# Router and layer norms: the inverse root as exp(-log/2) with a Newton step, activation tables loaded by hand

## Chip, cores and metric

One core of a Trainium2 chip. The metric is the device time of one execution of the program in microseconds (us); the median of the runs counts. The core's engines are TensorE (PE; PEld is its weight load), VectorE (DVE), ScalarE (ACT), GpSimd (POOL) and SyncE (SP), each with a queue of its own that is worked off in program order; they wait for each other through semaphores.

## What is computed

`x` holds 2 x 2048 rows of 128 floats. The reference does four layers on it, each added to `x`:

```
x = x + window_attention(layernorm(x))     # 16 heads of 64, rope, each row sees its 128-row block band
x = x + moe(layernorm(x))                  # 8 experts, top 2 of a softmax, 128 -> 512 -> 128, gelu(tanh)
x = x + full_attention(layernorm(x), W)    # one head of 128, scores of triu, softmax over the row
x = x + moe(layernorm(x))                  # the same experts again
layernorm(x) = (x - mean) / sqrt(var + 1e-5)
```

All of it is float32. Each row needs four inverse roots 1/sqrt(var + 1e-5), one per layer norm; all that the change touches is how these are worked out, and which table of functions ScalarE holds when.

## The kernel before

`x` stays in SBUF as 8 super-blocks of 4 tiles of 128 rows. The stages follow each other, each a block with a program for every engine:

- `norm_stage` 0 (L235 ff., 0 to 27 us): loads `x`, and normalises and transposes it. The rows come in spans of 4, 12 and 16 tiles. For each span DVE works out mean and variance + eps (L266 to L282, `tmp[:, 5]`), ACT takes the square root (L315), DVE the reciprocal (L286) and then (x - mean) * rstd (L292), and PE transposes (L335).
- `window_stage` (27 to 726 us): 64 units u = (super-block sb, chunk c of two heads), each of two halves p. PE issues projections (L699, L713), scores (L727), transposes of the probabilities (L736), values (L750), the transposition of the row sums (L757) and the output projection (L767). ACT takes the exponentials (L858, four instructions per half), copies the transposed probabilities (L867), adds the biases of q and k (L873, L880) and copies the spread sums (L894). DVE masks the scores and takes maxima (L938), does the rope (L946, L948), keeps v (L955), inverts the sums (L960), multiplies them in (L967) and adds the output to `x` (L974). POOL does the second half of the rope (L1064, L1074) and adds the output's bias to `x` (L1058).
- `tail_stage` (726 to 756 us): the routing of the last super-block, with nothing beside it.
- `expert_stage` 1 (756 to 909 us): rows gathered by expert, PE L1258, L1267 and L1285, gelu on ACT (L1304), scatter on POOL (L1244).
- `norm_stage` 2 (909 to 946 us): fetches and adds the experts' outputs (L219) and normalises as above.
- `full_stage` (946 to 1245 us): 2 batches of 40 pieces, with scores (PE L1487), copy (ACT L1564), maxima (DVE L1641 to L1648), exponentials (ACT L1571, L1574), transposes (PE L1496), values (PE L1505) and finish (DVE L1656 to L1672).
- `expert_stage` 3 (1245 to 1387 us), then the outputs are added and stored (to 1412 us).

Routing a super-block is laced into the attentions by the class `Router` (L373 ff.), 7 times in the window stage, once in the tail, 8 times in the full stage. Its steps stand at fixed places, written by hand, of the work of the next super-block: statistics (DVE L404 to L415, variance in `tmp[:, 5]`) at half (c, p) = (1, 1), root (ACT L419) and normalise (DVE L423 the reciprocal, L428 four tiles) at (2, 0), the transposition of the normed rows (PE L436) at (2, 1), copied by ACT (L441), logits (PE L446) at (3, 1), exponentials (ACT L460), and then the choice, the counts and the scatter to the experts (POOL L532, L540). In the full stage they go by pieces after the super-block's end: root at 0, normalise at 1, L436 at 2. In a half's program for DVE, maxima and rope come first, then `normalise(u - 1)` (L967), and the router's steps last; L428 stands there behind L967, and the next half's maxima (L938) behind L428.

ACT's functions lie in table sets: Sqrt in one, Exp in another, gelu(tanh) in a third. Wherever a function's set differs from the one that is loaded, the compiler puts in a table load (ACT_TABLE_LOAD), so a root in the middle of the attention has one ahead of it and one behind it, ahead of the next Exp.

A DVE step that needs the result of the one ahead of it waits for a semaphore that this one raises (`Chain.link`: L62 ff.), and so does the first instruction behind a step that was linked. The two lines at the heart:

```
nc.scalar.activation(tmp[:, 0, :], tmp[:, 5, :], ACT.Sqrt).then_inc(S["std"], 1)   # L419
self.link(nc.vector.reciprocal(rstd, tmp[:, 0, :]))                                 # L423
```

Of the kernel before, what the change touches and what calls it, by code (L numbers as in the profile page):

```python
# [9 lines left out]
ALU = mybir.AluOpType  # L10
ACT = mybir.ActivationFunctionType
# [33 lines left out]
START = 1  # L45
# [18 lines left out]
class Chain:  # L64
# [16 lines left out]
    def link(self, ins):  # L81
        self.mark(ins)
        self.wait()

def uses(k):
# [136 lines left out]
def norm_stage(nc, sems, tag, s, first=False, collect=False):  # L223

    with ExitStack() as ctx:  # L230
        m = Memory(nc, ctx)
        SPANS, XBUF = [(0, 1), (1, 4), (4, NSB)], 4
        stats = m.sb(f"stats{tag}", [P, TILES, 6])
        mean = m.sb(f"mean{tag}", [P, TILES])
        rstd = m.sb(f"rstd{tag}", [P, TILES])  # L235
        tmp = m.sb(f"tmp{tag}", [P, 6, TILES])
        tp = m.psum(f"tp{tag}", [P, 2, SB])
        S = s.signals[f"norm{tag}"]
        xn = m.sb(f"xn{tag}", [P, XBUF, SB_TILES, P])
        if collect:  # L240
            got = m.sb(f"got{tag}", [P, TOPK, TILES, P])
        block = ctx.enter_context(nc.Block())

        def tiles(i):
            return slice(i * SB_TILES, (i + 1) * SB_TILES)

        def span(n):
            return slice(SPANS[n][0] * SB_TILES, SPANS[n][1] * SB_TILES)

        def normalised(i):  # L250
            return xn[:, i % XBUF, :, :]

        if collect:
            @block.sync
            def _(sp):
                fetch_outputs(sp, s, got, range(0, NSB, 2))

        @block.vector
        def _(dve):
            ch = Chain(dve, S["chain"])  # L260

            def statistics(n):
                for i in range(*SPANS[n]):
                    r = tiles(i)
                    if first:
                        dve.wait_ge(s.s_x[x_parts(i)], 16 * X_PARTS[x_parts(i)])  # L266
                    if collect:
                        combine(nc, ch, s, got, i, 1)
                    for t in range(r.start, r.stop):
                        ins = nc.vector.bn_stats(stats[:, t, :], s.x[:, t, :])  # L270
                ch.link(ins)
                r = span(n)
                me, mo, ve, vo = (stats[:, r, k] for k in (1, 4, 2, 5))
                ch.mark(nc.vector.tensor_tensor(tmp[:, 0, r], me, mo, ALU.add))
                ch.mark(nc.vector.tensor_tensor(tmp[:, 1, r], me, mo, ALU.subtract))
                ch.link(nc.vector.tensor_tensor(tmp[:, 2, r], ve, vo, ALU.add))
                ch.mark(nc.vector.tensor_scalar(mean[:, r], tmp[:, 0, r], 0.5, None, ALU.mult))
                ch.link(nc.vector.scalar_tensor_tensor(tmp[:, 3, r], tmp[:, 1, r], 0.25, tmp[:, 1, r],
                                                       ALU.mult, ALU.mult))
                ch.link(nc.vector.scalar_tensor_tensor(tmp[:, 4, r], tmp[:, 2, r], 1.0 / HID, tmp[:, 3, r],  # L280
                                                       ALU.mult, ALU.add))
                nc.vector.tensor_scalar(tmp[:, 5, r], tmp[:, 4, r], EPS, None, ALU.add).then_inc(S["var"], 1)  # L282

            def normalise(n):
                dve.wait_ge(S["std"], START + n + 1)
                ch.link(nc.vector.reciprocal(rstd[:, span(n)], tmp[:, 0, span(n)]))  # L286
                for i in range(*SPANS[n]):
                    if i >= XBUF:
                        dve.wait_ge(S["tp"], START + i - XBUF + 1)
                    for k in range(SB_TILES):  # L290
                        t = i * SB_TILES + k
                        ins = nc.vector.tensor_scalar(normalised(i)[:, k, :], s.x[:, t, :], mean[:, t:t + 1],  # L292
                                                      rstd[:, t:t + 1], ALU.subtract, ALU.mult)
                    ins.then_inc(S["xn"], 1)

            for n in range(len(SPANS) + 1):
                if n < len(SPANS):
                    statistics(n)
                if n > 0:
                    normalise(n - 1)  # L300
                if first and n == 1:
                    for k, (w, high, low) in enumerate(((s.wq, s.wqh, s.wql), (s.wk, s.wkh, s.wkl))):
                        dve.wait_ge(S["high"], START + k + 1)
                        nc.vector.tensor_tensor(low[:, :, :], w[:, :, :], high[:, :, :].bitcast(F32), ALU.subtract)

        @block.scalar
        def _(act):
            if first:
                load_on_act(act, s)
            if collect:  # L310
                fetch_outputs(act, s, got, range(1, NSB, 2))
            for n in range(len(SPANS) + 1):
                if n < len(SPANS):
                    act.wait_ge(S["var"], START + n + 1)
                    nc.scalar.activation(tmp[:, 0, span(n)], tmp[:, 5, span(n)], ACT.Sqrt).then_inc(S["std"], 1)  # L315
                if first and n == 0:
                    act.wait_ge(s.s_wqk, 32)
                    for w, high in ((s.wq, s.wqh), (s.wk, s.wkh)):
                        nc.scalar.copy(high[:, :, :], w[:, :, :]).then_inc(S["high"], 1)
                if n > 0:  # L320
                    for i in range(*SPANS[n - 1]):
                        act.wait_ge(S["tp"], START + i + 1)
                        nc.scalar.copy(s.xT[:, i * SB:(i + 1) * SB], tp[:, i % 2, :]).then_inc(S["xT"], 1)

        @block.tensor
        def _(pe):
            if first:
                first_values(pe, s, AT_ONCE)
            pe.wait_ge(s.s_const, CONSTS)
            for i in range(NSB):  # L330
                pe.wait_ge(S["xn"], START + i + 1)
                if i >= 2:
                    pe.wait_ge(S["xT"], START + i - 1)
                for t in range(SB_TILES):
                    ins = nc.tensor.transpose(tp[:, i % 2, t * P:(t + 1) * P], normalised(i)[:, t, :], s.ident[:, :])  # L335
                ins.then_inc(S["tp"], 1)

        if first:
            @block.sync
            def _(sp):  # L340
                load_on_sp(sp, s)
                first_values(sp, s, [stage for stage in s.signals if stage not in ("norm0", *AT_ONCE)])

            @block.gpsimd
            def _(pool):
                window_constants(nc, pool, s)

class Router:

    LINKS = 30

    def __init__(self, nc, m, s, tag, bufs, primed):
        self.nc, self.s, self.S, self.nth, self.bufs, self.primed = nc, s, s.signals[f"norm{tag}"], tag // 2, bufs, primed
# [60 lines left out]

    def root(self, act, g):
        act.wait_ge(self.S["var"], START + g + 1)
        self.nc.scalar.activation(self.tmp[:, 0, :], self.tmp[:, 5, :], ACT.Sqrt).then_inc(self.S["std"], 1)  # L419

    def normalise(self, dve, g):
        self.hold(dve, self.S["std"], START + g + 1)
        self.link(self.nc.vector.reciprocal(self.rstd[:, :], self.tmp[:, 0, :]))  # L423
        if self.primed or g >= self.bufs:
            self.hold(dve, self.put[self.buf(g)],
                      16 * self.primed + 16 * TOPK * SB_TILES * (g // self.bufs if isinstance(g, int) else g))
        for t in range(SB_TILES):
            ins = self.nc.vector.tensor_scalar(  # L428
                self.xw[:, self.buf(g), 0, t, 0:HID], self.tile(g, t),
                self.mean[:, t:t + 1], self.rstd[:, t:t + 1], ALU.subtract, ALU.mult)  # L430
        ins.then_inc(self.S["xn"], 1)
# [150 lines left out]
def tail_stage(nc, sems, s, rt):  # L582

    with ExitStack() as ctx:
# [33 lines left out]

        @block.scalar
        def _(act):  # L620
            rt.root(act, g)
            rt.read(act, g, tp[:, :])
            rt.exponentials(act, g)
            act.wait_ge(s.s_late, 64)
            for e in range(EXPERTS):
                nc.scalar.copy(s.w1h[:, e, :], s.w1[:, e, :]).then_inc(S["high"], 1)
# [15 lines left out]
def window_stage(nc, sems, s, rt):  # L642
# [3 lines left out]
    with ExitStack() as ctx:  # L646
# [206 lines left out]
        def _(act):  # L853
# [36 lines left out]
            def read_sums(u):  # L890
# [2 lines left out]
                    act.wait_ge(S["norm"], START + u)  # L893
                nc.scalar.copy(rT[:, :], even).then_inc(S["r_sb"], 1)  # L894

            act.wait_ge(s.s_small, 16 * s.n_small)
            high_x(0)
            for v in range(2):
# [243 lines left out]
def expert_stage(nc, sems, tag, s, result=None):  # L1142
# [5 lines left out]
    with ExitStack() as ctx:  # L1148
# [147 lines left out]
        def _(act):  # L1296
# [10 lines left out]
            def body(jj, k, expert_of):  # L1307
# [4 lines left out]
                if not outside(jj, k, 1):  # L1312
# [2 lines left out]
                        act.wait_ge(S["y"], START + j)  # L1315
                    gelu(j + 1, k + 1, e)

            e = expert(act, 0)
            read(0, 0)
            read(1, 1)  # L1320
# [67 lines left out]
def full_stage(nc, sems, s):  # L1388
# [6 lines left out]
    with ExitStack() as ctx:  # L1395
# [142 lines left out]
        def _(act):  # L1538
            def route(b, g):
# [4 lines left out]
                for j in at(b, g, TURN):  # L1544
                    rt.read(act, j, bank(g))

            for b in range(BATCH):
                for a in range(8):
                    act.wait_ge(S["proj"], START + 12 * b + a + 1)
# [293 lines left out]
```

## Time and profile before

| | us |
|---|---|
| median of 3 runs | 1412.03 |
| lowest and highest run | 1408.63 and 1413.19 |
| the profiled execution's own time | 1413.85 |
| its span in the trace | 1412.1 |

PE is busy for 83% of the span, DVE for 72%, ACT for 63%, POOL for 51%. A row of a timeline is: start in us, duration in us (of all instructions of a group of equal ones in a row), engine, line, operation, the tile written <- the tiles read, shape, number of instructions, and in brackets the idle time of the engine just before with what ended it. A row of the view by line is: line, engine, operation, tiles, number | busy time and mean ns of one | idle time just before, with its releasers. [...]

### The profile page before, as it was taken

To read this page: it belongs to the slowest core of one execution; us is meant where nothing else is said; L and a number is where in the kernel's file an instruction comes from. 1 tells how busy PE (TensorE), PEld (TensorE's weight loads), DVE (VectorE), ACT (ScalarE), POOL (GpSimd) and SP (SyncE) were. 2 spreads that over 40 slices of the span, in tenths; PEclk is the share of its full clock that TensorE was granted. 3 is DMA by queue.
4 is the path that set the end of the run, shared out by engine and by line. 5 is a ranking of instruction groups with operands and counts; after the bars stand their busy time and mean duration, and the time that the engine had idled before them with its cause. 6 is when DMAs were issued, how large, how long until landed. Compare 5 with 4: busy or idle time off the path is not lost. (4 is left out here: it accounts for less than half of the span.)

```text
span 1412.1 us, 31428 instructions
## 1 busy us (share of the span) xinstructions
PE 1176.0 (83%) x9572; PEld 1002.8 (71%) x9572; DVE 1011.9 (72%) x3622; ACT 883.8 (63%) x2277; POOL 724.4 (51%) x793
## 2 busy tenths in 40 slices
PE   3899999999999999999954999439878887269992
PEld 2688777887878878777844999326665666269992
DVE  7577787877878777787835766377786878646674
ACT  2688878777787787878743555227765666235551
POOL 2766667686675867767523565300022213526662
PEclk9999999999999999999976999759998899679996
DMA  8999999200000000000031222210000000112225
GB/s 246 185 186 180 183 182 177 35 16 2 9 9 1 17 1 15 3 4 15 2 135 52 79 70 68 87 49 1 1 16 16 18 14 20 38 54 72 77 67 183
DMA packets 116433, 91.37 MB, mean 65 GB/s; under 512 B 8827, under 2 KB 105102, under 8 KB 116032
## 3 DMA queue, kind: packets, MB, share of 16 engines
q1 hardware_dynamic: 103072, 66.86, 24.5%
q0 software_dynamic: 9120, 16.94, 3.6%
q10 hardware_dynamic: 4096, 5.80, 1.1%
q8 instruction: 71, 1.16, 0.4%
q14 instruction: 74, 0.61, 0.2%
HBM read 30.08 MB, written 61.37 MB: 65 GB/s over the span
## 5 line engine op out<-in xcount | busy, mean ns | idle before, releaser
L858 ACT ACTIVATE sc<-sc,mx 128x256 f32<-128x256 f32 x512 | 253.9, 499 | 12.6 <-DVE mx L938 12.5
L1244 POOL DMA_INDIRECT yt<-yo,xt x156 | 162.6, 1042 | 140.8 <-DVE yo L1349 112.5
L938 DVE CUSTOM_DVE_ANT_0 sc<-ps,masks 128x256 f32<-128x256 f32 x512 | 186.6, 420 | 51.5 <-PE ps L727 45.0
L1064 POOL TENSOR_TENSOR rot<-rot,sin 128x512 f32<-128x512 f32 x128 | 163.0, 1273 | 116.6 <-DVE rot L946 115.0
L867 ACT COPY pT<-pt 128x512 f32<-128x512 f32 x256 | 139.1, 589 | 114.6 <-PE pt L736 113.0
L540 POOL DMA_INDIRECT xg<-r_xw,r_slot x128 | 126.9, 992 | 160.8 <-DVE r_slot L517 128.4
L1304 ACT ACTIVATE hT<-ph,b 128x256 f32<-128x256 f32 x312 | 122.3, 476 | 89.0 <-PE ph L1267 89.0
L736 PE MATMUL pt<-ident,sc 128*128 128x128 f32 x1024 | 145.8, 284 | 26.6 <-ACT rT L894 12.5
L736 PEld LDWEIGHTS pt<-ident,sc 128*128 128x128 f32 x1024 | 111.2, 143 | 73.5 <-issue 55.7
L1285 PE MATMUL py<-w2s,hT 128*128 128x128 f32 x1248 | 152.5, 276 | 0.7 <-ACT hT L1304 0.5
L1285 PEld LDWEIGHTS py<-w2s,hT 128*128 128x128 f32 x1248 | 146.2, 192 | 1.5 <-ACT hT L1304 1.5
L727 PE MATMUL ps<-K,Q 64*128 64x256 f32 x1024 | 145.3, 402 | 2.1 <-DVE mx L938 2.1
L750 PE MATMUL po<-pT,V 128*64 128x128 f32 x2048 | 140.3, 279 | 0.0
L1267 PE MATMUL ph<-xh,w1s 128*128 128x256 f32 x624 | 134.8, 299 | 0.0
L750 PEld LDWEIGHTS po<-pT,V 128*64 128x64 f32 x2048 | 109.5, 137 | 14.9 <-issue 1.8
L727 PEld LDWEIGHTS ps<-K,Q 64*128 64x128 f32 x1024 | 88.3, 186 | 30.2 <-issue 20.7
L1267 PEld LDWEIGHTS ph<-xh,w1s 128*128 128x128 f32 x624 | 105.4, 196 | 0.0
L858 ACT ACTIVATION_READ_ACCUMULATOR sc<-sc,mx 128x1 f32 x512 | 97.3, 190 | 0.0
L1505 PEld LDWEIGHTS bpo<-bV,bpT 128*128 128x128 f32 x544 | 78.0, 206 | 25.0 <-issue 21.4
L946 DVE STREAM_SHUFFLE rot<-lin 128x512 f32<-128x512 f32 x128 | 93.8, 733 | 0.0
L1267 PE MATMUL ph<-xl,w1s 128*128 128x256 f32 x312 | 89.8, 288 | 0.0
L1074 POOL TENSOR_TENSOR K<-turned,rot 128x512 f32<-128x512 f32 x64 | 81.9, 1280 | 5.0
(239 smaller groups left out, 2589.0 us busy)
## 6 DMA issues: line engine op xcount, KB each, us to landing
xg<-zeros SPq DMA_DIRECT2D x76, 520.0 KB, 12.0
xt<-xg SPq DMA_DIRECT2D x78, 130.0 KB, 2.1
got<-yt SPq DMA_DIRECT2D x8, 512.0 KB, 8.2
got<-yt ACTq DMA_DIRECT2D x8, 512.0 KB, 8.8
yt<-yo,xt POOLq DMA_INDIRECT x156, 2.3
xg<-r_xw,r_slot POOLq DMA_INDIRECT x128, 2.3
w<-in_w SPq DMA_DIRECT2D x1, 2048.0 KB, 8.9
out_x<-x SPq DMA_DIRECT2D x8, 256.0 KB, 4.9
```

The lines of the kernel that those rows point to most:

```text
L540: self.nc.gpsimd.indirect_dma_start(out=rows, out_offset=bass.IndirectOffsetOnAxis(ap=self.slot[:, self.buf(g), r, t:t + 1], axis=0), in_= ...
L727: ins = nc.tensor.matmul(ps[:, h, (b % 2) * 2 * P:(b % 2 + 1) * 2 * P], Q[r, c % QBUF, b * P:(b + 1) * P], K[r, c, b * P:(b + 2) * P], sta ...
L736: ins = nc.tensor.transpose(pt[:, b % 2, h, kb, :], sc[:, b, h, kb * P:(kb + 1) * P], s.ident[:, :])
L750: ins = nc.tensor.matmul(po[h * HD:(h + 1) * HD, c % 2, b * P:(b + 1) * P], V[:, c, b + kb, h, :], pT[:, b % 2, h, kb, :], start=(kb == 0) ...
L858: nc.scalar.activation(sc[:, b, h, :], sc[:, b, h, :], ACT.Exp, scale=-1.0, bias=mx[:, b, h:h + 1], accum_out=ls[:, c % 2, b, h:h + 1]).th ...
L867: nc.scalar.copy(pT[:, b % 2, :, :, :], pt[:, b % 2, :, :, :]).then_inc(S["pt"], 1)
L938: nc.vector.tensor_tensor_reduce(sc[:, b, h, :], ps[:, h, (b % 2) * 2 * P:(b % 2 + 1) * 2 * P], masks[:, 0 if first else 1, :], -float(HD) ...
L1064: ch.mark(nc.gpsimd.tensor_tensor(rot[:, which, :], rot[:, which, :], s.sin[:, pos(v // CHUNKS)], ALU.mult))
L1244: nc.gpsimd.indirect_dma_start(out=s.yt, out_offset=bass.IndirectOffsetOnAxis(ap=xt[:, k, r, HID:HID + 1].bitcast(U32), axis=0), in_=yo[:, ...
L1267: ins = nc.tensor.matmul(ph[:, k % 2, i, :], w[a], x[:, k % 2, :], start=(n == 0), stop=(n == 2))
L1285: ins = nc.tensor.matmul(py[:, k % 2, r * P:(r + 1) * P], hT[:, k % 2, i, r * P:(r + 1) * P], w2s[:, k % 2, i, :], start=(i == 0), stop=(i ...
L1304: nc.scalar.activation(hT[:, k % 2, i, :], ph[:, k % 2, i, :], ACT.Gelu_apprx_tanh, bias=s.b1[:, bass.ds(e * HCHUNKS + i, 1)]).then_inc(S[ ...
```

## The change

ACT works out exp(-0.5 * ln(var + eps)), which is the inverse root itself, into the place of the root; Ln and Exp are taken from one table set (number 6). DVE does a Newton step on it, y * (1.5 - 0.5 * var * y * y), in three instructions that wait for each other, in the reciprocal's place.
```diff
--- before.py
+++ after.py
@@ -81,6 +81,28 @@
     def link(self, ins):
         self.mark(ins)
         self.wait()
+
+
+EXP_LN, GELU = 6, 11
+
+
+def functions(nc, which):
+
+    nc.scalar.add_instruction(mybir.InstLoadActFuncSet(act_func_set_id=which, name=nc.get_next_instruction_name()))
+
+
+def inverse_root(nc, act, of, tmp, signal, done):
+
+    nc.scalar.activation(tmp, of, ACT.Ln).then_inc(signal, 1)
+    act.wait_ge(signal, done - 1)
+    nc.scalar.activation(tmp, tmp, ACT.Exp, scale=-0.5).then_inc(signal, 1)
+
+
+def refine(nc, link, out, y, of, t1, t2):
+
+    link(nc.vector.scalar_tensor_tensor(t1, y, -0.5, of, ALU.mult, ALU.mult))
+    link(nc.vector.tensor_tensor(t2, t1, y, ALU.mult))
+    link(nc.vector.scalar_tensor_tensor(out, t2, 1.5, y, ALU.add, ALU.mult))
 
 
 def uses(k):
@@ -282,8 +304,9 @@
                 nc.vector.tensor_scalar(tmp[:, 5, r], tmp[:, 4, r], EPS, None, ALU.add).then_inc(S["var"], 1)
 
             def normalise(n):
-                dve.wait_ge(S["std"], START + n + 1)
-                ch.link(nc.vector.reciprocal(rstd[:, span(n)], tmp[:, 0, span(n)]))
+                dve.wait_ge(S["std"], START + 2 * n + 2)
+                r = span(n)
+                refine(nc, ch.link, rstd[:, r], tmp[:, 0, r], tmp[:, 5, r], tmp[:, 1, r], tmp[:, 2, r])
                 for i in range(*SPANS[n]):
                     if i >= XBUF:
                         dve.wait_ge(S["tp"], START + i - XBUF + 1)
@@ -309,10 +332,11 @@
                 load_on_act(act, s)
             if collect:
                 fetch_outputs(act, s, got, range(1, NSB, 2))
+            functions(nc, EXP_LN)
             for n in range(len(SPANS) + 1):
                 if n < len(SPANS):
                     act.wait_ge(S["var"], START + n + 1)
-                    nc.scalar.activation(tmp[:, 0, span(n)], tmp[:, 5, span(n)], ACT.Sqrt).then_inc(S["std"], 1)
+                    inverse_root(nc, act, tmp[:, 5, span(n)], tmp[:, 0, span(n)], S["std"], START + 2 * n + 2)
                 if first and n == 0:
                     act.wait_ge(s.s_wqk, 32)
                     for w, high in ((s.wq, s.wqh), (s.wk, s.wkh)):
@@ -349,7 +373,7 @@
 class Router:
 
 
-    LINKS = 30
+    LINKS = 32
 
     def __init__(self, nc, m, s, tag, bufs, primed):
         self.nc, self.s, self.S, self.nth, self.bufs, self.primed = nc, s, s.signals[f"norm{tag}"], tag // 2, bufs, primed
@@ -416,11 +440,12 @@
 
     def root(self, act, g):
         act.wait_ge(self.S["var"], START + g + 1)
-        self.nc.scalar.activation(self.tmp[:, 0, :], self.tmp[:, 5, :], ACT.Sqrt).then_inc(self.S["std"], 1)
+        inverse_root(self.nc, act, self.tmp[:, 5, :], self.tmp[:, 0, :], self.S["std"], START + 2 * g + 2)
 
     def normalise(self, dve, g):
-        self.hold(dve, self.S["std"], START + g + 1)
-        self.link(self.nc.vector.reciprocal(self.rstd[:, :], self.tmp[:, 0, :]))
+        self.hold(dve, self.S["std"], START + 2 * g + 2)
+        refine(self.nc, self.link, self.rstd[:, :], self.tmp[:, 0, :], self.tmp[:, 5, :], self.tmp[:, 1, :],
+               self.tmp[:, 2, :])
         if self.primed or g >= self.bufs:
             self.hold(dve, self.put[self.buf(g)],
                       16 * self.primed + 16 * TOPK * SB_TILES * (g // self.bufs if isinstance(g, int) else g))
@@ -618,6 +643,7 @@
 
         @block.scalar
         def _(act):
+            functions(nc, EXP_LN)
             rt.root(act, g)
             rt.read(act, g, tp[:, :])
             rt.exponentials(act, g)
@@ -893,6 +919,7 @@
                     act.wait_ge(S["norm"], START + u)
                 nc.scalar.copy(rT[:, :], even).then_inc(S["r_sb"], 1)
 
+            functions(nc, EXP_LN)
             act.wait_ge(s.s_small, 16 * s.n_small)
             high_x(0)
             for v in range(2):
@@ -1315,6 +1342,7 @@
                         act.wait_ge(S["y"], START + j)
                     gelu(j + 1, k + 1, e)
 
+            functions(nc, GELU)
             e = expert(act, 0)
             read(0, 0)
             read(1, 1)
@@ -1544,6 +1572,7 @@
                 for j in at(b, g, TURN):
                     rt.read(act, j, bank(g))
 
+            functions(nc, EXP_LN)
             for b in range(BATCH):
                 for a in range(8):
                     act.wait_ge(S["proj"], START + 12 * b + a + 1)
```

## Rows read from the trace of the kernel before

**Rows 1.** The windows by stage: the window stage and the full stage (busy time of each engine, PEclk).

```profile
27.20:726.00 698.80, 660.78 (x5888) 546.67 (x5888) 531.23 (x1959) 540.17 (x1516) 479.50 (x536) 0.98 0.39 65
...
946.00:1245.00 299.00, 220.35 (x1262) 168.74 (x1262) 215.04 (x809) 167.24 (x330) 68.89 (x74) 0.87 0.05 15
```

**Rows 2.** The view by line: loads of the root's table; PE's transposes; the normed rows' transposes.

```profile
L736 PE MATMUL pt<-ident,sc 128*128 128x128 f32 x1024 | 145.8, 284 | 26.6 <-ACT rT L894 12.5 <-issue 7.3 <-ACT sc L858 6.1
...
L419 ACT ACT_TABLE_LOAD x16 | 20.5, 1283 | 7.2 <-PEq L646 6.9
...
L436 PE MATMUL bpt<-ident,r_xw 128*128 128x128 f32 x32 | 7.0, 358 | 6.1 <-DVE r_xw L428 6.1
```

**Rows 3.** The timeline of one routed super-block in the window stage (406 to 415 us).

```profile
406.89 1.28 ACT L419 ACT_TABLE_LOAD   x1
...
409.25 0.68 DVE L955 COPY V<-pt 128x512 f32<-128x512 f32 x1
...
410.13 1.26 POOL L1074 TENSOR_TENSOR Q<-turned,rot 128x512 f32<-128x512 f32 x1
...
411.32 0.66 PE L736 MATMUL pt<-ident,sc 128*128 128x128 f32 x4 [1.75 <-ACT rT L894]
...
411.36 1.27 POOL L1058 TENSOR_TENSOR x<-x,bo 128x512 f32<-128x512 f32 x1
...
411.39 0.69 DVE L967 TENSOR_TENSOR oT<-po,rT 128x512 f32<-128x512 f32 x1 [1.46 <-ACT rT L894]
...
412.00 0.17 DVE L423 RECIPROCAL r_rstd<-r_tmp 128x4 f32<-128x4 f32 x1
...
412.20 1.27 DVE L428 TENSOR_SCALAR r_xw<-x,r_mean,r_rstd 128x128 f32<-128x128 f32 x4
...
414.46 0.60 PE L436 MATMUL pt<-ident,r_xw 128*128 128x128 f32 x4
```

**Rows 4.** The same timeline at the last of the seven (668 us), POOL and DVE.

```profile
667.91 1.27 POOL L1058 TENSOR_TENSOR x<-x,bo 128x512 f32<-128x512 f32 x1
...
668.58 1.46 DVE L428 TENSOR_SCALAR r_xw<-x,r_mean,r_rstd 128x128 f32<-128x128 f32 x4
```

**Rows 5.** One line's instructions: L409, a DVE step with two SBUF inputs, 16 times.

```profile
L409 DVE TENSOR_TENSOR r_tmp<-r_stats x16: 165/166/1295, 146.9 to 1212.2; 128x4 f32<-128x4 f32 x16
```

**Rows 6.** The windows, from one L757 to the next, around two such events.

```profile
319.92:333.79 13.87, 12.04 (x96) 9.76 (x94) 10.21 (x42) 11.89 (x29) 7.95 (x10) 0.88 0.00 1
...
405.99:418.70 12.71, 10.53 (x95) 8.57 (x94) 10.18 (x42) 11.78 (x29) 7.44 (x8) 1.00 0.01 3
```

**Rows 7.** The timeline of norm stage 2: DVE's small steps and the last span's reciprocal.

```profile
936.63 0.18 DVE L280 SCALAR_TENSOR_TENSOR tmp<-tmp 128x16 f32<-128x16 f32 x1
...
936.84 0.17 DVE L282 TENSOR_SCALAR tmp<-tmp 128x16 f32<-128x16 f32 x1
...
940.27 0.24 DVE L286 RECIPROCAL rstd<-tmp 128x16 f32<-128x16 f32 x1
...
940.54 0.35 DVE L292 TENSOR_SCALAR xn<-x,mean,rstd 128x128 f32<-128x128 f32 x1
```

**Rows 8.** The timeline of the window stage's first exponentials.

```profile
44.25 1.28 ACT L858 ACT_TABLE_LOAD   x1
...
46.78 0.45 PE L736 MATMUL pt<-ident,sc 128*128 128x128 f32 x1 [3.42 <-ACT sc L858]
```

**Rows 9.** The timeline of a routed super-block in the full stage (1044 us).

```profile
1044.02 0.55 PE L1496 MATMUL bpt<-ident,U 128*128 128x128 f32 x3 [3.42 <-ACT U L1574]
...
1045.64 1.09 PE L436 MATMUL bpt<-ident,r_xw 128*128 128x128 f32 x4 [1.07 <-DVE r_xw L428]
```

**Rows 10.** The timeline of the tail's root and reciprocal.

```profile
729.44 0.21 ACT L419 ACTIVATE r_tmp<-r_tmp 128x4 f32<-128x4 f32 x1 [0.68 <-DVE r_tmp L415]
...
729.68 0.18 DVE L423 RECIPROCAL r_rstd<-r_tmp 128x4 f32<-128x4 f32 x1 [0.27 <-ACT r_tmp L419]
```

**Rows 11.** The timeline of the second expert stage's first gelu.

```profile
1255.07 0.82 PE L1285 MATMUL py<-w2s,hT 128*128 128x128 f32 x5 [0.53 <-ACT hT L1304]
```

## Prediction

> **What bounds the kernel now.** I read the windows by stage first. The window stage is half of the time, and there PE is busy for 661 of 699 us; in the full stage PE works 220 of 299 us and DVE 215, so neither fills it [rows 1]. What a table load costs in the window stage must therefore show as an idle PE. The view by line names it: 16 loads of 1.283 us for the root, as many back, and of the 26.6 us for which PE is idle ahead of L736, 12.5 are a wait for L894, an ACT copy. In the full stage PE waits 6.1 us in all for the normed rows, which is DVE's work [rows 2]. So I went to the timeline of one routed super-block in each attention and followed who is late, and then did the same for the tail, the norm stages and the first gelu. 0.3% of the time, 4.2 us, is about what a measurement of this kernel can tell from no change.
>
> **Norm stages.** There DVE works without a gap; the reciprocal of 16 columns takes 0.27 us to the next instruction, and a small step that waits for the one ahead of it 0.21 [rows 7]. Three such steps are 0.60 to 0.63 us, so each span loses 0.33, and six spans (three in each of two stages) **+2.0 us**. A second ACT instruction for each root is hidden: DVE normalises the span before meanwhile. The last span has no later work to hide behind, but its root is asked for well before. Bounds: 0, if DVE isn't the limit, to +2.2.
>
> **Start of the window stage.** The load of Exp stands between ACT's last copy and the first exponential, with PE waiting 3.42 us in all for that [rows 8]. The load by hand goes out at the stage's start, when ACT has nothing to do. **-1.3 us**, the load's 1.28; 0 at worst, if PE then waits for maxima instead.
>
> **The seven super-blocks routed in the window stage.** All seven look like [rows 3]. ACT loads the root's table at 406.89, takes the root, loads Exp back, and is 2.6 us behind; PE stands for 1.75 us at L736, and DVE for 1.46 ahead of L967, both for L894. Without the loads, less 0.25 for a second ACT step, both waits end. What is late next is the chain root, normalise, L436. L967 can start when L955 ends, at 409.93, and ends near 410.6; the refinement follows it and L428 follows that. PE, 1.75 earlier, would reach L436 at 412.7 instead of 414.46, and stand there until L428 is done.
>
> When is L428 done? Here POOL comes in. It has L1074 from 410.13 and L1058 from 411.36 to 412.63, and neither depends on the tables. Before, L428 starts at 412.20 and takes 1.27 us; at the last super-block, L1058 ends at 669.18 and L428, started at 668.58, takes 1.46 [rows 4]. Both ends are 0.84 to 0.86 us behind the end of L1058: its first tile is held until POOL is done. So L428 can't end before about 413.5 however early the root is, and of PE's 1.75 us it gets back some 0.75 at best (L436 at 413.6 or 413.7). The new steps can be held as well: L409, 128x4 with two SBUF inputs, takes 0.17 us in the median, and 1.30 at most [rows 5]; all three steps of the refinement have two SBUF inputs, where the reciprocal has one. If one of them gets behind L1058, two steps (0.4) and all four tiles (some 1.1) come behind 412.63: L436 at 414.3, a gain of 0.1 to 0.2; if two of them are held, at up to 414.7, a loss of 0.2. So each event is worth from -0.75 to +0.2; I take -0.25, nearer to the held case, which the 1.30 us of L409 shows on this engine pair. Seven: **-1.75 us**, with ends at -5.3 and +1.4. PE's idle time thus moves from L736 to L436. What stands behind L428 on DVE is the next half's maxima (L938), for which ACT's exponentials and then PE wait.
>
> [...]
>
> **Tail.** Nothing lies beside this chain: the root's step takes 0.24 us from its start to DVE's next [rows 10], so a second one is +0.25, and the refinement 0.60 for 0.20 [rows 3, 7]. **+0.65 us**. Both loads that go had been hidden, one behind the statistics, one behind PE's transposes, and so are worth nothing.
>
> **Full stage.** Here the root's load falls into time in which ACT waits for the variance. The load back is seen: PE waits 3.42 us for an exponential at 1044.02. But PE then waits again, 1.07 us, at L436 for L428 [rows 9]: DVE is later than ACT, and the first wait only takes time that the second would. DVE's chain there goes from the root through the next copy of scores and its maxima to the normalisation, so it gets the second ACT step (+0.25) and the refinement (+0.40), and loses no load. Where DVE isn't held by the copy, it is +0.40 or less. With eight super-blocks between 0.40 and 0.65, some of them at places with slack, I take 0.5: **+4.0 us**. The ends: 0, if that first wait is after all what sets the pace, and +5.2.
>
> **Expert stages.** The load of gelu's table leaves the way of the first gelu; in the second stage PE stands 0.53 us for its result [rows 11], in the first one it hardly does. **-0.6 us**; 0 at worst. The load by hand is issued while ACT waits for the first rows.
>
> Sum: 2.0 - 1.3 - 1.75 + 0.65 + 4.0 - 0.6 = **+3.0 us**. The profiled execution took 1413.85 us, 1.8 over the median, so it would be 1416.9 there; from the median of 1412.03 I get **1415.0 us**. The semaphores raised by two cost nothing, as no instruction is added for it.
>
> **Rivals.** (1) *The stall changes hands, as above*: 1415.0, with its own range, from the ends of the window and full terms, of 1411 to 1418. Chance 0.52.
>
> (2) *The refinement isn't held, and the clock gains.* If POOL lets the three small steps through, each event gives back 0.75, 3.5 us more than I took. Three of the seven events show a granted clock of 0.88 behind PE's wait and take some 13.9 us from one L757 to the next, where the other four take 12.7 at 1.00 [rows 6]; with PE standing for 1 us instead of 1.75 those three may keep 1.00, 1.16 each. 3.0 - 3.5 - 3.5 = -4.0: 1408.0. For it speaks that L428 itself is held for one tile alone; against it L409. Chance 0.24, about half of it below -4.2.
>
> (3) *Slower: PE's wait at L436 is the longer one, and the clock drops.* Before, PE stands for 1.75 us and works in between until L436; afterwards it stands once, behind more work at full clock. This decides when the wait at L436 is over 1.75: then the four events that kept 1.00 fall to half the full clock for a while as the other three do, and one in the full stage, where two waits become one long one. Five times 1.16 is 5.8: +8.8, 1420.8. For it: the three that fall had the same 1.75 as the others, so the margin is thin. Against it: by my sum the new wait is no longer than the old. Chance 0.20.
>
> (4) *The change doesn't do what it says*: loads stay, because Ln and Exp after all don't lie in one set. Then the gains of 1.3, 1.75 and 0.6 are gone and the refinement is paid in the window too (7 x 0.65): 3.0 + 3.65 + 4.55 = +11.2, 1423. The rows can't tell. Chance 0.04.
>
> **Chances.** Faster by over 0.3%: half of (2) and a little of (1), if the full stage hides its steps: 0.13 + 0.05 = 0.18. Slower: most of (3), (4), and (1) where the window gives nothing: 0.17 + 0.04 + 0.11 = 0.32. Same: 0.36 of (1), 0.11 of (2), 0.03 of (3): 0.50. The range reaches from the lower half of (2), 1406, to just over (3), 1421; some 0.2 is left out, at both ends.
>
> **What would show it.** Seven table loads in the trace, none between 30 and 726 us. L736 no longer waits for L894; L436 waits for L428, 1.3 to 1.7 us, and L428 ends as far behind L1058 as before or later; at least one step of the refinement takes far over 0.2 us beside L1058 or L1074. In the full stage the wait at L1496 shrinks by about 1.3, the one at L436 grows by as much and 0.4 to 0.65 more. The norm stages grow by 1.0 each, the tail by 0.65. I am wrong if L428 ends by 412.9 in the window's events, if the full stage's span falls, or if the granted clock of the seven events changes.

## Result and the profile after

The changed kernel takes 1416.87 us in the median of 16 runs, the kernel before 1412.97 in as many beside them: a ratio of 1.0029, 95% interval 1.0022 to 1.0036, so it is **slower by 3.9 us**, just inside the 0.3% that I called "same". Forecast were +3.0 us and a range of 1406 to 1421. The execution that was profiled took 1415.18 us, among the shortest of its kernel's 16 (1415.14 to 1418.07), the one before 1413.85, above its median: the two traces lie 1.3 us apart where the medians lie 3.9 apart. Single stages below are therefore compared with the traces of the experiments too, where the stage is unaltered.

The view by line of the changed kernel, first the table loads, then PE's transposes of probabilities and of normed rows, then the three steps of the refinement:

```profile
L91 ACT ACT_TABLE_LOAD x7 | 9.0, 1283 | 65.5 <-PEq L1423 23.9 <-issue 23.2 <-PEq L609 11.0
...
L762 PE MATMUL pt<-ident,sc 128*128 128x128 f32 x1024 | 144.5, 282 | 10.7 <-issue 7.2 <-ACT sc L884 2.6 <-ACT rT L920 0.3
...
L461 PE MATMUL bpt<-ident,r_xw 128*128 128x128 f32 x32 | 7.8, 390 | 15.9 <-DVE r_xw L453 15.9
...
L461 PE MATMUL pt<-ident,r_xw 128*128 128x128 f32 x28 | 4.4, 280 | 12.9 <-DVE r_xw L453 12.9
...
L103 DVE SCALAR_TENSOR_TENSOR r_tmp<-r_tmp 128x4 f32<-128x4 f32 x16 | 8.4, 524 | 0.5 <-ACT r_tmp L98 0.5
...
L104 DVE TENSOR_TENSOR r_tmp<-r_tmp 128x4 f32<-128x4 f32 x16 | 9.8, 612 | 0.6
...
L105 DVE SCALAR_TENSOR_TENSOR r_rstd<-r_tmp 128x4 f32<-128x4 f32 x16 | 2.6, 163 | 0.5
```

Seven loads are left, none of them at a root. The kernel before has 38: 18 directly ahead of a root (L419 16, L315 2), 18 of an exponential (L858 8, L1571 5, L1574 3, L460 2) and 2 of a gelu (L1304). In the changed kernel's trace 22 Ln (L96) and 22 Exp (L98) alternate with no load between the two of a pair, and the last load ahead of each pair is one of set 6: here both come from that one set. Of the 12.5 us that PE waited for the spread sums in [rows 2] 0.3 us are left. In their place stand 12.9 us for the normed rows in the window stage (`pt`), and in the full stage that wait grew from 6.1 to 15.9 us (`bpt`). L103 and L104 take 0.5 and 0.6 us in the mean, where L105, which is the same size, takes 0.16. The timeline of the super-block that answers to [rows 3] shows why:

```profile
408.03 0.68 DVE L994 TENSOR_TENSOR oT<-po,rT 128x512 f32<-128x512 f32 x1
...
408.31 1.29 POOL L1101 TENSOR_TENSOR Q<-turned,rot 128x512 f32<-128x512 f32 x1
...
408.62 1.00 DVE L103 SCALAR_TENSOR_TENSOR r_tmp<-r_tmp 128x4 f32<-128x4 f32 x1
...
409.56 1.27 POOL L1085 TENSOR_TENSOR x<-x,bo 128x512 f32<-128x512 f32 x1
...
409.66 1.20 DVE L104 TENSOR_TENSOR r_tmp<-r_tmp 128x4 f32<-128x4 f32 x1
...
410.89 0.16 DVE L105 SCALAR_TENSOR_TENSOR r_rstd<-r_tmp 128x4 f32<-128x4 f32 x1
...
411.09 1.11 DVE L453 TENSOR_SCALAR r_xw<-x,r_mean,r_rstd 128x128 f32<-128x128 f32 x4
...
412.35 0.63 PE L461 MATMUL pt<-ident,r_xw 128*128 128x128 f32 x4 [1.86 <-DVE r_xw L453]
```

The first step sits behind POOL's L1101 until it ends at 409.60, the second behind L1085 until 410.83; the third and the four tiles go unhindered. PE comes early and stands for 1.86 us. The windows, from one L783 (PE's transposition of the row sums) to the next, for the event in the third and that in the fourth routed super-block, against [rows 6] (the third figure from the end is PEclk, the granted share of TensorE's full clock; the 0.88 is 3.4 us at 0.50, from 327.14, and 1.00 around them):

```profile
317.93:331.96 14.03, 12.18 (x95) 9.57 (x94) 12.10 (x44) 9.53 (x28) 8.13 (x10) 0.88 0.01 1
404.18:416.78 12.60, 10.74 (x95) 8.58 (x94) 12.09 (x44) 9.38 (x28) 6.83 (x7) 1.00 0.00 1
```

12.71 became 12.60: of PE's 1.75 us the change gives back 0.11. At L461 itself it had gained more. Counted from the first of these two L783, L461 starts at 8.17 us where L436 started at 8.47 [rows 3, 6], so 0.30 earlier. In the kernel before, PE had stood a second time at L736, for exponentials that were late behind the same table loads:

```profile
412.40 0.63 PE L736 MATMUL pt<-ident,sc 128*128 128x128 f32 x4 [0.43 <-ACT sc L858]
```

That wait is gone too, so PE reaches L461 about 1.75 + 0.43 us earlier, not 1.75, and stands there the longer. Some 0.2 us of the 0.30 goes again behind L461. The next half's maxima come after L453 on DVE, ACT waits 2.60 us for them, and its last exponential ends at 415.39; the second half of the transposes starts behind that, after a gap in PE's weight loads:

```profile
412.92 0.51 ACT L884 ACTIVATE sc<-sc,mx 128x256 f32<-128x256 f32 x1 [2.60 <-DVE mx L965]
...
415.60 0.42 PEld L762 LDWEIGHTS pt<-ident,sc 128*128 128x128 f32 x4 [0.18 <-issue]
```

One thing I hadn't looked for stands at the start of the window stage. ACT's load by hand goes out ahead of its cast of `xT` (L914, before L888), for which POOL's L1071 and then PE's first projection wait:

```profile
28.26 1.28 ACT L91 ACT_TABLE_LOAD   x1 [0.27 <-PEq L252]
...
29.56 0.62 ACT L914 CAST xh<-xT 128x512 fp32r<-128x512 f32 x1
...
30.26 1.26 POOL L1071 TENSOR_TENSOR xl<-xT,xh 128x512 fp32r<-128x512 f32 x1 [1.36 <-ACT xh L914]
...
31.67 0.76 PE L725 MATMUL pj<-xh,wqh 128*128 128x512 f32 x1 [4.29 <-POOL xl L1071]
```

### The profile page after: what moved, and what is told of

Its sections match the earlier page's. It is cut to its first block and busy times, and to the rows that moved or that the text cites. A ratio compares the mean times of both kernels' runs of the same rounds, so it can differ in the third digit from the quotient of the medians.

```text
span 1413.4 us, 31463 instructions
## 1 busy us (share of the span) xinstructions
PE 1174.3 (83%) x9572; PEld 1001.4 (71%) x9572; DVE 1031.1 (73%) x3666; ACT 848.4 (60%) x2268; POOL 727.0 (51%) x793
## 5 line engine op out<-in xcount | busy, mean ns | idle before, releaser
L762 PE MATMUL pt<-ident,sc 128*128 128x128 f32 x1024 | 144.5, 282 | 10.7 <-issue 7.2
L1101 POOL TENSOR_TENSOR Q<-turned,rot 128x512 f32<-128x512 f32 x64 | 82.0, 1281 | 5.0
```

What stands on the lines that cost most here:

```text
L762: ins = nc.tensor.transpose(pt[:, b % 2, h, kb, :], sc[:, b, h, kb * P:(kb + 1) * P], s.ident[:, :])
```

## Experiments

The theories: **A**, in the window stage POOL's additions hold the normalisation, and the table exchange hides behind that; in the full stage a longer chain on DVE costs some 0.5 us at each of 8 roots. **B**, the exchange alone set those events. **C**, it is the second ACT instruction that costs. **D** and **E** are about POOL's addition of the bias (where it stands decides alone; or it costs the same wherever it stands), **F** about the full stage (only the clock's stretches, or only the refinement). All ratios are to the kernel before on the same chip.

**1. POOL's addition at another place, before and after.** In both kernels, one line:

```diff
-                    if c == 2:
+                    if c == 5:
                         add_bias(sb)
```

> The kernel before, with GpSimd's addition of the output bias moved from half (2, 0) to half (5, 0) of each super-block. Theory A (in the window stage GpSimd's additions hold the normalisation, and the table exchange hides behind that): no change beyond 1 us, since PE comes to the transposition of the normed rows late anyway, after its wait of 1.75 us for the spread sums; VectorE's L428 should fall from 1.27 to about 1.1 us. Theory B (the exchange alone sets these events, GpSimd is no part of it): no change either. So this one is the fourth corner for the next two.

> The changed kernel with the same addition moved to half (5, 0). Theory A: the first refinement step is still held behind GpSimd's L1101 (1.00 us), the second falls from 1.20 to 0.17, the normed rows are ready 1.0 us earlier, and PE's wait at L461 goes from 1.85 to about 0.8 us. Seven events: -7 us against the changed kernel, and up to -2.5 more where the clock no longer falls: 3 to 6 us faster than before. Theory B (the chain of root, three steps and normalisation is as long as it is without GpSimd): within 1 us of the changed kernel, 3 to 5 slower than before, with a wait at L461 of over 1.5 us.

Measured: 1422.69 us, ratio 1.0083 (1.0066 to 1.0101), for before, against both theories; and 1413.50, 1.0013 (1.0002 to 1.0024), for after, not the 3 to 6 us faster that A expected. The event itself did what A said, with a wait of 0.8 us as in the timeline of experiment 5 below, and a routed unit of 11.58 instead of 12.61 us; no event fell to a lower clock any more. The price stands elsewhere: at (5, 0) the addition holds the router's L492 (two SBUF inputs; at each of the seven places one more of its instructions takes 1.19 to 1.20 us, where 0.17 is the median), for which PE's count L497 waits. The view of PE's waits, of the kernel before with the addition moved (total us, times, longest):

```profile
PE pt L497 <- DVEq L493: 7.3, 7, 1.5
```

Before, that wait is 0.5 us, once. So A is borne out for the event, but the place was badly chosen. In the kernel before, an event at full clock takes 12.72 us with the addition beside it and without: there the addition cost nothing, hidden behind the table exchange, and moving it only added a price.

**2. The table loads put back around each root of the window stage.**

```diff
                 if routed(sb, c, p, ROOT):
+                    functions(nc, EXP_LN)
                     rt.root(act, sb - 1)
+                    functions(nc, EXP_LN)
```

> The changed kernel with two table loads by hand around each root of the window stage, so that ScalarE is 2.6 us behind there as before; nothing else differs. Theory A: the exchange was hidden by the normalisation that GpSimd holds. PE waits 1.75 us at L762 again in place of 1.85 at L461, each event comes to 12.7 us, +0.1 over the changed kernel: +0.7 in all, at most +3 with the clock. Theory B (the 12.5 us of waits at L736 were the price of the exchange): +12 over the changed kernel.

Measured: 1417.15 us, ratio 1.0040 (1.0025 to 1.0055), where the change has 1.0029 (1.0022 to 1.0036): the 14 loads cost at most a few us (1.6 by the two ratios), not 12, and B falls. A routed unit takes 12.95 us, 0.35 over the change where A said 0.1:

```profile
411.72 1.28 POOL L1087 TENSOR_TENSOR x<-x,bo 128x512 f32<-128x512 f32 x1
...
412.09 0.66 PE L762 MATMUL pt<-ident,sc 128*128 128x128 f32 x4 [1.99 <-ACT rT L920]
...
412.77 0.25 DVE L103 SCALAR_TENSOR_TENSOR r_tmp<-r_tmp 128x4 f32<-128x4 f32 x1
...
413.06 0.16 DVE L104 TENSOR_TENSOR r_tmp<-r_tmp 128x4 f32<-128x4 f32 x1
```

PE waits at the old place, now 1.99 us (1.75 and 0.24 for the second ACT step), and the refinement comes so late that POOL hardly holds it (L103 takes 0.25 us here, 0.41 at most in the seven, against 1.00 in the change).

**3. Without the Newton step.** ACT takes exp(+log/2), DVE one reciprocal; the refinement is left out.

```diff
-    nc.scalar.activation(tmp, tmp, ACT.Exp, scale=-0.5).then_inc(signal, 1)
+    nc.scalar.activation(tmp, tmp, ACT.Exp, scale=0.5).then_inc(signal, 1)
...
-        refine(self.nc, self.link, self.rstd[:, :], self.tmp[:, 0, :], self.tmp[:, 5, :], self.tmp[:, 1, :],
-               self.tmp[:, 2, :])
+        self.link(self.nc.vector.reciprocal(self.rstd[:, :], self.tmp[:, 0, :]))
```

(the same in the norm stages)

> The changed kernel without the Newton step: ScalarE takes exp(+log/2), the root, and VectorE one reciprocal of it, as before; the tables stay as in the change. What it leaves out is the Newton step, so the root is as exact as ScalarE's tables give it. Theory A: the reciprocal has one SBUF input and isn't held; the normalisation still ends 0.85 us behind GpSimd's L1085, so each event of the window gains 0.75: -5. Norm stages -2.0, tail -0.4, full stage -0.4 at each of 8 roots, -3.2. In all -10.8 against the changed kernel, about 7 faster than before, up to 9 with the clock. Theory C (what the change pays is the second ScalarE instruction and its wait, not the three steps): within 3 us of the changed kernel.

Measured: 1402.82 us, ratio 0.9939 (0.9924 to 0.9954): 8.6 us faster than before by the ratio, some 12.7 faster than the change. C falls. The event:

```profile
404.50 1.29 POOL L1100 TENSOR_TENSOR Q<-turned,rot 128x512 f32<-128x512 f32 x1
...
404.80 0.17 DVE L447 RECIPROCAL r_rstd<-r_tmp 128x4 f32<-128x4 f32 x1
...
405.01 2.60 DVE L452 TENSOR_SCALAR r_xw<-x,r_mean,r_rstd 128x128 f32<-128x128 f32 x4
...
405.75 1.27 POOL L1084 TENSOR_TENSOR x<-x,bo 128x512 f32<-128x512 f32 x1
...
407.76 0.63 PE L460 MATMUL pt<-ident,r_xw 128*128 128x128 f32 x4 [1.08 <-DVE r_xw L452]
```

The reciprocal takes its 0.17 us in the middle of POOL's instruction, which L103 and L104 did not in the change's event. Of the four tiles of L452, two are held instead (0.86 and 1.31 us, the others 0.33 each), and the last ends 0.59 us behind POOL. The unit takes 11.84 us, -0.77 against the change as expected, and all seven events take 11.8 to 12.0 us, none of them 13.9.

**4. The addition at (0, 0), and the full stage by itself.** `c == 0` in the line of experiment 1, for before, after and the kernel of experiment 3:

> The kernel before with GpSimd's addition of the output bias at half (0, 0) of each super-block, where VectorE has no routing step to hold. Theory A: PE still loses 1.75 us to the spread sums in each of the seven events, VectorE's L428 merely ends earlier: 0 to 1 us faster than before, with 2 either way from the clock. Theory D (where GpSimd's addition stands decides alone, with or without the table exchange): some 7 us faster.

> The changed kernel with that addition at half (0, 0). Theory A: units with a routed event take 11.58 us as they did with the addition at (5, 0), and no other unit gets longer: 7 x 1.03 and the 2.6 us of two clock drops, some 9.8 us faster than the changed kernel, 6 faster than before. Theory E (the addition costs about as much wherever it stands): within 2 us of the run with the addition at (5, 0), 0 to 2 slower than before.

> exp(+log/2) and the reciprocal, without the Newton step, and the addition at half (0, 0). Theory A: L428 is then held by L1101 alone, which ends 1.25 us ahead of where L1085 ended, so that PE's wait of 1.08 us at L461 goes and a routed unit comes to 10.8: another 7 x 1.07 = 7.5, 17 us faster than before. Theory E: no faster than without the move, some 10 faster than before.

Measured: 1422.71 us (1.0086, 1.0072 to 1.0101), 1413.11 (1.0009, 0.9999 to 1.0019) and 1403.10 (0.9945, 0.9930 to 0.9961). Again the events did as A said (11.44 to 11.61 us in the second, 10.7 to 10.9 with PE waiting 0.1 us in the third), and the sum as E said. Here POOL still has scatters to issue (in the first of the three L1058 starts at 396.35 us, and scatters of 1.03 and 0.97 us follow at 397.78 and 399.11) and is itself late; PE's waits of that kernel:

```profile
PE pt L757 <- POOL rb L1096: 8.8, 6, 1.5
```

1.4 us before. The fourth kernel of that set has the square root, the reciprocal and both loads back in the full stage only (`old` is set for its router alone; `away` makes the next Exp load set 6 back):

```diff
+        if self.old:
+            self.nc.scalar.activation(self.tmp[:, 0, :], self.tmp[:, 5, :], ACT.Sqrt).then_inc(self.S["std"], 1)
+            return
...
                 for j in at(b, g, ROOT):
+                    functions(nc, SQRT)
                     rt.root(act, j)
+                    away.append(j)
```

> The changed kernel with the square root, the reciprocal and both table exchanges back at the 8 routed super-blocks of the full stage, loaded by hand at the places where they stood before. Theory A (the longer chain on VectorE costs 0.5 us for each of the 8, and the exchange was hidden): 4 us faster than the changed kernel, up to 1.6 less or more by where a stretch of lower clock falls, so within 2 us of before. Theory F (the full stage's 2.4 us are the clock's stretches alone): within 1 us of the changed kernel.

Measured: 1412.95 us, ratio 1.0013 (1.0003 to 1.0024) where the change has 1.0029. By the ratios that is 2.3 us faster than the change, with intervals that overlap by 0.0002. The traces of these two have the same clock at the stage's start (1.00 over its first 10 us), and from PE's first projection (L1474 before) to the last row's finish (L1672 before) the change takes 4.06 us more. Not all of that need be the chain: over the stage the change's trace spends 47.8 us at half the clock (PEclk 0.50), this one 41.0. The second routed super-block, variance to L461, in the change:

```profile
1039.42 0.17 DVE L439 TENSOR_SCALAR r_tmp<-r_tmp 128x4 f32<-128x4 f32 x1
...
1041.10 0.55 PE L1524 MATMUL bpt<-ident,U 128*128 128x128 f32 x3 [2.19 <-ACT U L1603]
...
1044.51 1.09 PE L461 MATMUL bpt<-ident,r_xw 128*128 128x128 f32 x4 [2.86 <-DVE r_xw L453]
```

and with the old root there:

```profile
1039.62 0.17 DVE L441 TENSOR_SCALAR r_tmp<-r_tmp 128x4 f32<-128x4 f32 x1
...
1042.48 0.55 PE L1533 MATMUL bpt<-ident,U 128*128 128x128 f32 x3 [3.36 <-ACT U L1623]
...
1044.10 0.98 PE L470 MATMUL bpt<-ident,r_xw 128*128 128x128 f32 x4 [1.07 <-DVE r_xw L462]
```

5.09 us against 4.48, +0.61; the first wait shrinks by 1.17, the second grows by 1.79.

**5. The addition at (6, 0).** `c == 6` in the same line, and the last kernel with the full stage's old root as well:

> The kernel before with GpSimd's addition of the output bias at half (6, 0), a unit with 4 us of idle GpSimd, where VectorE's one held step waits behind the rope anyway. Theory A: the seven routed units stay at 12.7 us or 13.9 with a lower clock, since PE still waits 1.75 us for the spread sums, and no other unit gets longer: within 2 us of before. Theory E (the addition costs over 1 us for each super-block wherever it stands): 8 to 10 slower than before, as at (5, 0) and (0, 0).

> The changed kernel with the addition at half (6, 0). Theory A: routed units of 11.5 us as in the two runs with the addition elsewhere, and nothing paid for the move: 9 to 10 us faster than the changed kernel, 5 to 6 faster than before. Theory E: within 2 us of before.

> Root as exp(+log/2) and the reciprocal, no Newton step, with the addition at half (6, 0). Theory A: routed units of 10.8 us, 17 us faster than before. Theory E: 8 to 10 faster than before.

> The same with the square root and its two table exchanges back in the full stage alone, at the places where they stood before. Theory A (there the second ScalarE step is on the chain and the exchange is hidden): 1 to 2 us faster than without the exchanges, 18 to 19 faster than before, if the lower clock falls on as much work. Theory F (in the full stage only the three refinement steps cost): no difference beyond 1 us, or slower.

Measured: 1421.94 us (1.0078, 1.0060 to 1.0095), 1411.73 (0.9999, 0.9987 to 1.0010), 1402.93 (0.9946, 0.9930 to 0.9962) and 1401.83 (0.9936, 0.9920 to 0.9951). The event of the second:

```profile
406.30 1.29 POOL L1101 TENSOR_TENSOR Q<-turned,rot 128x512 f32<-128x512 f32 x1
...
406.61 1.00 DVE L103 SCALAR_TENSOR_TENSOR r_tmp<-r_tmp 128x4 f32<-128x4 f32 x1
...
407.64 0.16 DVE L104 TENSOR_TENSOR r_tmp<-r_tmp 128x4 f32<-128x4 f32 x1
...
407.84 0.16 DVE L105 SCALAR_TENSOR_TENSOR r_rstd<-r_tmp 128x4 f32<-128x4 f32 x1
...
408.04 1.11 DVE L453 TENSOR_SCALAR r_xw<-x,r_mean,r_rstd 128x128 f32<-128x128 f32 x4
...
409.30 0.63 PE L461 MATMUL pt<-ident,r_xw 128*128 128x128 f32 x4 [0.80 <-DVE r_xw L453]
```

With POOL's second addition away, L104 takes 0.16 us instead of 1.20 and nothing else of the chain changes: that L1085 holds it is shown. But the units from (6, 0) on, two of them with four scatters on POOL of 1.0 us each, take 0.9 us more per super-block, so that E holds for the sum at all three places tried. By its time the last kernel isn't to be told from the third, nor from that of experiment 3. Of these versions that of experiment 3 is the simplest that beats both kernels; it leaves out the Newton step.

What the times leave open in the full stage, the traces show. From the variance to the transposition of the normed rows, the eight super-blocks take together 28.4 us with the old root (the last kernel; 28.8 in that of experiment 4), 29.0 with the new tables and one reciprocal (the third), and 32.0 with the refinement (the second). So F's second half is right for the chain: the three steps are 3.0 of these us. The second ACT step is in it too, with 0.24 us at the second super-block (4.48, 4.72 and 5.09 us), and with 0.2 to 0.6 us in the sum. What the clock adds to the stage is not separated by this.

## Why the prediction held, and where it didn't

- **The stall changes hands** (rival 1, 0.52): shown. The wait at L736 for L894 went, one of 1.85 us at L461 came, seven times; I had written 1.3 to 1.7, and left out the 0.43 us at L736 that went as well. Two of the three steps are held, but the first gets through between POOL's two instructions, so it isn't the loss that I had for two. L461 came 0.30 us earlier, near the 0.25 that I took; the event gained only 0.11, because the exponentials behind it were late, a wait that I had named and not priced. The held steps took 1.00 us beside L1101 and 1.20 beside L1085, to within 0.03 us of these instructions' ends; L105 alone took 0.16.
- **The window term**, -1.75, came to 7 x 0.11 = 0.8, and 1.1 from the clock: three events fell to a lower one before (1.50, 1.15 and 1.17 us), two after (1.42 and 1.26). One event at full clock took 0.17 more than the others, so the seven gained 1.7 in all. That this is the size forecast is luck: the clock's part was not in the term.
- **The start of the window stage**, -1.3: this step failed, by 1.2. From the first projection to the first L736 the trace gained 1.42 us, but the load, for which I wrote that ACT had nothing to do, delays that projection by its own 1.28. The term is about -0.1. ACT had loaded the same set in norm stage 0, at 5.85 us, and runs only roots, copies and casts from there to this load at 28.26; whether it could go wasn't tried.
- **Norm stages**, +2.0: PE's first projection is 2.36 us later, 1.08 without that load; from the last L1285 of the expert stage to PE's first projection in the full stage it is 1.3 more. Together 2.4, a bit over the forecast. In experiment 3 this second stretch takes what it took before.
- **Tail**, +0.65: 0.66 became 1.27 us from the variance to L428, +0.61.
- **Full stage**, +4.0: the chain's 0.61 at one super-block and 4.06 over the stage against experiment 4's old root are near the forecast, though the eight chains together grew by 3.2 alone, and the clock was at half for longer (47.8 against 41.0 us). Against the profiled execution of before it is only 2.5, as that one spent 3.4 of the stage's first 10 us at half the clock (0.83 over the 10, with 26 of PE's matmuls in them), which the changed kernel's did not (1.00 and 38): an estimated 1.7 us, half of the 3.4.
- **Expert stages**, -0.6: the first L1285 comes 0.63 and 1.07 us earlier after PE's first transposition of gathered rows, together 1.7 and more than I took. It is no chance of one trace: that stretch takes 7.9 us in both stages of all four traces with gelu's load in its way, and 6.5 to 7.6 in the ten others (0.7 and 0.9 less in the mean).
- **Rival 2** falls, as the steps are held; its other half, that a wait of 1 us leaves the events their full clock, is what experiments 1, 3 and 5 show (0.79 to 1.10 us at the normed rows' transposes in the changed kernel with the addition moved and in the one without the Newton step, each of the seven events at 1.00). Rival 3 falls too: with a wait of 1.85 us no more events fell than with 1.75. A change of the granted clock in the events, which I had named as a sign of being wrong, did come, but to the good: two fell instead of three. Rival 4 falls with the seven loads.
- **The sum**: as measured the terms are 2.4 - 0.1 - 1.7 + 0.6 + 4.1 - 1.6 = +3.7 us, with the mean of the traces for the expert stages. The misses at the start (1.2 too hopeful) and in the expert stages (1.0 too careful) cancel; that +3.0 came out near the measured 3.9 is in part luck.

## What to carry to other kernels

A wait that ends last in a stage names only the first of several lateness chains: before pricing its removal, work out when the next instruction's other inputs come, here the normed rows, behind which all but 0.1 us of the gain was lost. Small VectorE steps that start beside a GpSimd instruction have to be priced from its trace and not from their own length: here two with two SBUF inputs took 1.00 and 1.20 us for 0.16 and ended with GpSimd's 1.29 and 1.27, where the reciprocal of experiment 3, with one, kept its 0.17 beside 1.29. With one reciprocal in the place of three such steps the same change of tables was 8.6 us faster than before; with them it was 3.9 slower. An instruction put "at the start" stands in a queue too: look at what is behind it, here L914 and PE's first projection, behind the load's 1.28 us.

## What I had not expected

The seven events kept the full clock (1.00) whenever PE's wait in them was 0.1 to 1.1 us (experiment 3, and after with the addition moved). Rival 2 had supposed so for a wait of 1 us; that it would hold in every event I hadn't expected. With one wait of 1.75 us 3 or 4 of 7 fell to 0.88 over the unit, with 1.85 to 1.99 us 2 of 7, at 1.1 to 1.7 us each. And GpSimd's one instruction of 1.27 us per super-block costs 0.9 to 1.2 us at each of the three other places tried, though that engine is busy for 51% of the span.
